# Interleaving of second products with the next block's first products in a top-1 mixture of experts: 16 instead of 9 of 23

### What does this kernel compute?

```python
def _L0_ffn_ref(x, w_router, w1, b1, w2, b2):
    B, S, H, F, E = (2, 2048, 1024, 4096, 8)
    ...
    probs = jax.nn.softmax(logits, axis=-1)
    sel = jnp.argmax(probs, axis=-1)
    ...
    for e in range(n_experts):
        h = jax.nn.relu(xt @ w1[e] + b1[e])
        y = h @ w2[e] + b2[e]
        m = (sel_t == e).astype(xt.dtype) * wgt_t
        out = out + m[:, None] * y
```

### What does the change do?

Per block 16 second products instead of 9 are held back and put one behind each of the first 16 first products of the next block; 7 instead of 14 are left to run by themselves at the end of the block. The number of instructions, the sizes, the buffers and the waits stay as they are; only TensorE's order differs. The last block has no next one: its 23 second products run at the end, as before.

```diff
-LAP = 9
+LAP = 16
```

### What does the profiler show before the change?

One profiled execution on the slowest core, in us unless ns is written; L12 is line 12 of the kernel. 1 busy time (PEld: TensorE's weight loads), 2 busy tenths in 40 slices (PEclk: granted clock), 3 DMA queues, 4 the chain that ended last, 5 costly groups with the idle time before them and its releaser, 6 DMA issues.

```text
span 2106.4 us, 37698 instructions; the slowest of 8 cores (2041.1 to 2106.4 us)
## 1 busy us (share of the span) xinstructions
PE 1665.7 (79%) x11451; PEld 857.6 (41%) x11537; DVE 1049.9 (50%) x1479; ACT 682.6 (32%) x1320; POOL 232.6 (11%) x268
## 2 busy tenths in 40 slices
PE   0888977878788887765459789898888889888894
PEld 0343443343333333222343445554444554445451
DVE  1121466777678775333325444455544345544447
ACT  2222244555455554322121122222222222222224
POOL 4210041111202111000140000000000000000002
PEclk9999989999889999878588999999999999999995
DMA  9999859999999999945882775555667645566624
GB/s 176 120 122 105 82 117 151 90 90 91 90 79 96 89 95 94 118 128 155 191 251 37 149 161 136 121 129 132 128 161 161 145 104 128 116 151 161 161 41 160
DMA packets 195955, 263.92 MB, mean 125 GB/s; under 512 B 6466, under 2 KB 144338, under 8 KB 191626
## 3 DMA queue, kind: packets, MB, share of 16 engines
q0 software_dynamic: 181072, 164.61, 61.9%
q1 hardware_dynamic: 14706, 96.89, 13.8%
HBM read 382.99 MB, written 88.49 MB: 224 GB/s over the span
## 4 chain that ended last, share of the span: by engine, by line
PE 44%; DMA 23%; DVE 19%; issue 11%; POOL 1%; ACT 1%; DVEq 0%; SPq 0%; ACTq 0%; POOLq 0%
PE ps L704 15%; DMA arena<-w 13%; DVE arena L1051 8%; DVE arena L839 6%; DMA arena<-x 6%; PE ps L514 5%; PE ps L603 3%; PE ps L569 3%; PE ps L615 3%; PE ps L575 3%; PE ps L782 2%; DMA arena<-wv 2%; PE ps L746 2%; PE ps L537 2%; PE ps L755 2%
## 5 line engine op out<-in xcount | busy, mean ns | idle before, releaser
L1051 DVE SCALAR_TENSOR_TENSOR arena<-ps,arena 128x1024 f32<-128x1024 f32 (+1 forms) x368 | 472.4, 1284 | 526.4 <-PE ps L782 335.4
L704 PE MATMUL ps<-arena 128*128 x3025 | 515.4, 310 | 59.4 <-DVE arena L1051 53.8
L704 PEld LDWEIGHTS ps<-arena 128*128 128x128 bf16 x3072 | 295.5, 97 | 241.6 <-issue 141.1
L1182 ACT ACTIVATE arena<-ps 128x256 bf16<-128x256 f32 x368 | 141.3, 384 | 772.0 <-PE ps L746 763.8
L839 DVE TENSOR_REDUCE arena<-ps 128x1 f32<-128x512 f32 (+3 forms) x576 | 334.1, 619 | 106.4 <-PE ps L514 58.5
L1103 ACT ACTIVATE arena<-ps 128x1024 bf16<-128x1024 f32 (+1 forms) x320 | 269.0, 891 | 295.9 <-PE ps L550 153.5
L514 PE MATMUL ps<-arena 64*128 64x512 bf16 (+3 forms) x640 | 183.4, 364 | 58.4 <-DVE arena L839 44.2
L782 PE MATMUL ps<-arena 128*128 128x512 bf16 x432 | 130.1, 438 | 82.6 <-DVE arena L1051 45.7
L361 POOL DMA_DIRECT2D w1b<-w x128 | 111.8, 1144 | 641.3 <-DMA w1b<-w 577.3
L391 POOL DMA_DIRECT2D arena<-w x32 | 28.6, 893 | 1044.3 <-PE ps L704 595.6
L537 PE MATMUL ps<-arena 64*128 64x512 bf16 (+3 forms) x640 | 127.8, 368 | 19.3 <-issue 15.3
(11 more groups left out here) (161 smaller groups left out, 1291.9 us busy)
## 6 DMA issues: line engine op xcount, KB each, us to landing
w1b<-w POOLq DMA_DIRECT2D x128, 512.0 KB, 41.7
arena<-w1b SPq DMA_DIRECT2D x32, 2048.0 KB, 10.1
arena<-w POOLq DMA_DIRECT2D x32, 2048.0 KB, 20.0
arena<-x SPq DMA_DIRECT2D x32, 512.0 KB, 8.1
x1d<-arena SPq DMA_DIRECT2D x16, 512.0 KB, 4.0
x1bd<-arena SPq DMA_DIRECT2D x16, 256.0 KB, 3.6
arena<-wq POOLq DMA_DIRECT2D x4, 512.0 KB, 15.8
arena<-wk POOLq DMA_DIRECT2D x4, 512.0 KB, 28.8
```

The source lines that it names most:

```text
L704: mm = t.matmul(out, lhsT, cols, start=begin, stop=end)
L1051: v.scalar_tensor_tensor(rows, ps[:, 4 + 2 * (m % 2):6 + 2 * (m % 2), :].rearrange("p a b -> p (a b)"), weight, rows, ALU.mult, ALU.add).t ...
```

### How fast was the old version?

| | |
|---|---|
| time, median of 3 runs (lowest to highest) | 2161.04 us (2099.58 to 2200.53) |
| profiled execution: its own time | 2107.97 us |
| span of its slowest core (core 2); all cores | 2106.4 us; 2041.1 to 2106.4 us |
| TensorE busy | 1665.7 us (79%) |
| VectorE busy | 1049.9 us (50%) |
| ScalarE busy | 682.6 us (32%) |
| shares of the chain that ended last | PE 44%, DMA 23%, DVE 19%, issue 11% |

### What was expected?

W2's second-half load, no longer covered by single first products, bounds the stretch: 88 us plus 53 us contention, about 140 us more on 2108 to 2161 us, giving 2248 to 2301; forecast 2268 us, range 2190 to 2350.

### Did it help?

New time over old: 1.0781, so slower.

The changed kernel took 2269.45 us (median of 4 runs, 2260.49 to 2286.88). Against the kernel before the ratio is 1.0781, with a 95% interval from 1.0655 to 1.0908: slower. (The ratio leaves out the executions in which one die ran slower, which is why it is not the ratio of the plain medians; the kernel before has 2137.66 us over its four runs here and 2103.65 us over 13 runs beside the experiments.) The profiled execution took 2269.14 us, its slowest core (core 0) 2267.6 us; the median span of the eight cores went from 2072 to 2229 us.

A forecast was written before the change was run, and what follows sets the result against it.

The forecast's parts named there:

- The main cause: Between last held-back product and next block's first one: stretch stays at the W2 load's 20.4 us, 5.9 us more per block.
- The order itself: Per block, seven more pairs, fewer single products: saves 3.5 us, 53 us over 15 blocks, if only TensorE and VectorE counted.
- The rival: TensorE's order: pairs, PSUM buffers and adds hinder each other, at least 80 us slower without the load; no chance given.
- Sharing with other transfers: W1's other half, issued into the load of W2's second half, delays its landing 0 to 6 us, taken 3.5: 53 us.
- the rest of the load: W2's second half, uncovered, before contention: seven pairs paid, only seven adds regained, 5.9 us per block, 88 us over 15.
- TensorE's clock: While TensorE stands waiting for the load: longer standing may lower the granted clock; nothing added for it.
- The base: Time of the kernel before, to which about 140 us is added: executions between the profiled 2108 and the median 2161 us.

### Why was the prediction right?

A block of the mixture of experts has 23 first products (with W1) and 23 second ones (with W2). The change runs 16 instead of 9 of the second products between first products of the next block, and leaves 7 instead of 14 first products by themselves. Forecast were 2268 us; 2269.45 us were measured. The mechanism was right; that the two numbers meet within 2 us is partly luck (steps 3 and 4). The steps:

1. **The main cause: the load of W2's second half is no longer covered.** It can be issued only when the last held-back second product is done, and 7 instead of 14 single first products (1.3 us each) then lie between it and its use. The prediction took the stretch from issue to use as fixed by the load. So it is: TensorE's wait for this load went from 8.7 to 212 us in all (medians of the eight cores; 35.3 to 240.5 us on the slowest cores), 14 us in each of 15 blocks. Issuing the load at that late point in the old order alone gave 2328.93 us, 11% over the kernel before, with the same wait (241.6 us on the slowest core). Leaving the load out turned the change into a gain (step 2).

2. **The order itself saves what was said.** The step was: seven adds per block leave a stretch where VectorE needs 1.38 us each and hide behind pairs at TensorE's pace, 3.5 us per block, 53 us in all. With the load left out, sixteen interleaved took 2018.07 us and nine 2081.46, 63 us apart; the stage itself, from its first first product to its last, was 56 us shorter. The rival, that second products beside first ones run slower than alone, is refuted with it.

3. **Sharing with other transfers was undersized, the rest of the load oversized.** The prediction took 20.4 us from issue to landing, the slowest core's figure before, and let the second half of the next block's W1, issued in the middle of the load, add 0 to 6 us; it took 3.5. That makes 23.9 us, and the median core has 23.5. But with this transfer left out the load lands after 18.4 us, so the transfer adds 5.1. The wait fell by 5.0 us per block (212 to 137 us) and the time by 91 us, to 2178.39 us, where 53 us were forecast for the sharing. What the uncovered load costs without it is 65 us by the median spans (2072 to 2137) and 84 by the ratio (1.0402), where 88 were forecast. So the two terms were off in opposite directions. Issued after the load instead, the transfer freed nearly as much (212 to 145 us of wait), but came late itself by 13 us in all on the median core, more on some, and the time did not fall. The next half of W2, which is issued at the same moment but in the queue of the load itself, takes nothing: issued later, it left the time at 2269.12 us. Whether the transfers share the DMA engines or the memory behind them, no run tells. The Trainium skill ("DMA: Bandwidth & Descriptors", section "Queues, rings and completion order") says that each DMA engine goes round between the queues that have work for it. The 5.0 us taken by the transfer from SyncE's queue agree with that. The Trainium skill says on the same page (section "Two DMAs through the same engine are not ordered") that descriptors within one queue of an engine start in order. The transfer behind the load in the same queue, which takes nothing, agrees with that.

4. **The sum, and luck.** Over the median core: 203 us more wait for the load, 56 us less by the order, together 147 us; the median span grew by 156 us. What is left over goes with TensorE's clock, which the prediction named but put at nothing. Behind the long wait the second products by themselves take 11.2 us per block where they take 10.0 with the load left out (medians of the cores, blocks 2 to 15); in the old order, with 14 of them, it is 21.3 us with the load issued late and 20.1 with it left out. That is 1.2 us per block, some 17 us in all, and the rows below show the lower clock in that stretch; no run separates the clock from the wait. With it the sum is 164 us, 8 more than the spans. The forecast's own sum was 140 us, and by the ratio the change cost 164 (2269.45 / 1.0781 = 2105 us before). It was added to a base of 2128 us, from executions between 2108 and 2161. The base was 23 us too high and the sum 24 us too low, and so the forecast met the time.

5. **Why most of the loss is on every core.** The prediction took the load's 20.4 us and the 2.14 us wait from the slowest core. On six of the others the old order covered the load almost wholly (2.7 to 14.4 us of waits in all). The old order left the load just enough to hide behind; with half of the cover gone, all cores wait alike (206.7 to 240.5 us).

The clock around the wait, by stretches of one block in the changed kernel, core 0 (us, busy of PE, PEld, DVE, ACT, POOL, then the granted clock as a share of 2.4 GHz, DMA share, GB/s):

```profile
1400.80:1410.40 9.60, 8.86 (x75) 5.83 (x72) 0.86 (x1) 4.53 (x14) 1.54 (x2) 1.00 0.87 250
1410.40:1413.80 3.40, 0.01 (x1) 0.00 (x0) 0.00 (x0) 0.37 (x1) 0.20 (x1) 0.89 1.14 183
1413.80:1428.50 14.70, 0.00 (x0) 0.14 (x2) 0.00 (x0) 0.00 (x0) 0.00 (x0) 0.50 1.05 260
1428.50:1434.00 5.50, 5.49 (x14) 1.68 (x14) 2.92 (x3) 0.00 (x0) 0.00 (x0) 0.54 1.12 213
1434.00:1438.70 4.70, 3.31 (x14) 1.06 (x13) 4.39 (x4) 0.00 (x0) 0.00 (x0) 1.00 0.49 91
```

TensorE stands idle from 1410.4 on, the clock falls to its lower level, 1.2 GHz (0.50), and is still there for most of the 5.5 us after the load has landed (0.54); then it is back at 2.4 GHz. In the kernel before, whose wait in the block of the rows was 2.14 us, these stretches are at full clock:

```profile
1427.20:1429.30 2.10, 0.00 (x0) 0.13 (x2) 0.00 (x0) 0.37 (x1) 0.37 (x1) 1.00 0.87 178
1429.30:1434.00 4.70, 3.56 (x15) 1.22 (x14) 3.47 (x3) 0.00 (x0) 0.00 (x0) 1.00 1.00 321
```

At the lower level TensorE needs 5.49 us for 14 matmuls, 0.39 us each, where it needed 3.56 us for 15, and VectorE gets 2.92 us of adds done in 5.5 us where it got 3.47 in 4.7. The adds behind the wait, changed kernel, core 0:

```profile
1430.18 1.28 DVE L1051 SCALAR_TENSOR_TENSOR arena<-ps,arena 128x1024 f32 x1 [28.51 <-PE ps L782]
1431.88 1.28 DVE L1051 SCALAR_TENSOR_TENSOR arena<-ps,arena 128x1024 f32 x1 [0.42 <-PE ps L782]
1433.65 6.84 DVE L1051 SCALAR_TENSOR_TENSOR arena<-ps,arena 128x1024 f32 x5 [0.48 <-PE ps L782]
```

The first add starts 1.67 us after the first second product (1428.51), where it took 0.98 us before (1429.34 to 1430.32), and the next two follow after 1.70 and 1.77 us instead of 1.38. From then on VectorE sets the pace again, 1.37 us each, and nothing more is lost. So the lower clock costs about 1.2 us per block and not the whole time that it lasts.

### What carries over to other kernels?

Before work is moved away from a stretch, list the loads that are issued at its start and used at its end: the work moved may be their only cover, and a stretch whose wait is near zero on most cores may be just long enough. Here moving 9 us of cover cost 14 us of wait per block, for a gain of 3.5 us from the better balance of two engines. Look also at which transfers an earlier end of the stretch lets loose on the DMA engines: one from another queue, issued into the awaited load, added 5 us, while one behind it in the same queue added nothing.

### What did the runs show of the hardware?

How long a 2 MB load took here depended on what ran beside it, and on its queue. A half of W2 (from GpSimd, cast from f32) landed in 14.4 us alone, in 18.4 us beside one half of W1 in SyncE's queue and in 23.5 us beside two. Another half of W2, issued behind it in its own queue, held it up by nothing that can be seen (219 us of wait in all when it was issued later, 212 us when it was not).

TensorE's clock cost less here than its rows suggest: in the block shown it is at 1.2 GHz for about 20 us, but TensorE is idle for 15 us of these, and the adds on VectorE bound most of the rest. The stretch behind the wait grew by 1.2 us.
